# An xLSTM layer and a dense mixture of attention experts: values at the end of the cycle, rank 0's copies among the exponentials

### What does this kernel compute?

```python
x = x + xlstm(layernorm(x), W, b, input_bias, scale)      # gates, running max, scan, rms norm
# mixture, on layernorm(x):
h = relu(layernorm(x @ rW1.T + rb1) * ln_g + ln_b)
probs = softmax(h @ rW2.T + rb2)
tp, ti = top_k(probs, 2); tp = tp / tp.sum(-1, keepdims=True)
for each expert e:
    q, k, v = x @ qW[e].T + qb[e], ...                    # 16 heads of 8
    o = softmax(q @ k.T / sqrt(8)) @ v                    # per head, 256 x 256
    acc += (o @ oW[e].T + ob[e]) * gate[e]
x = x + acc
```

### What does the change do?

On TensorE the values of pair n - 2 move from behind the scores to the end of the cycle, and the router's parts that use `ps_v` ahead of the query and key projection. The turned probabilities get two half banks in PSUM (one for each half of a rank) and four buffers in SBUF instead of two. ScalarE copies rank 0 in two halves between its exponentials, and rank 1 after all of them. VectorE computes the factors of each rank by itself, and its orders and those of GpSimd follow; some parts of the router change banks.

```diff
@@ tiles
-        probT = [sb(f"probT{i}", [128, 1024]) for i in range(2)]
+        probT = [sb(f"probT{i}", [128, 1024]) for i in range(4)]
-        ps_t = ps("ps_t", [128, 1024])
+        ps_t = [ps(f"ps_t{i}", [128, 512]) for i in range(2)]
@@ GpSimd
             def cycle(b, p, q2, q1):
                 n = PAIRS * b + p
+                if q2 is not None and p == 0:
+                    rsqrt(rms, ms, "ms_ready", "rms_ready", q2)
                 if q2 is not None and p == 4:
                     norm_affine(q2)
-                if exists(n - 3):
+                if exists(n - 3) and p != 4:
                     summed(n - 3, (p - 3) % PAIRS, b if p >= 3 else b - 1)
                 if exists(n - 1):
-                    scaled(n - 1, (p - 1) % PAIRS, 0)
                     scaled(n - 1, (p - 1) % PAIRS, 1)
-                if q2 is not None and p == 0:
-                    rsqrt(rms, ms, "ms_ready", "rms_ready", q2)
+                if exists(n - 3) and p == 4:
+                    summed(n - 3, (p - 3) % PAIRS, b)
                 if q1 is not None and p == 0:
                     rsqrt(rs1, ve1, "ve1_ready", "rs1_ready", q1)
                 if q2 is not None and p == 1:
@@ -264,6 +264,7 @@
                     rsqrt(rs3, ve3, "ve3_ready", "rs3_ready", q2)
                 if q1 is not None and p == 4:
                     input_times_z(q1)
+                scaled(n, p, 0)
@@ ScalarE
-            def to_sbuf(n, r):
-                act.wait_ge(s["pT_ps"], 2 * n + r + 1)
-                act.activation(probT[r][:, :], ps_t[:, :], ACT.Copy).then_inc(s["pT_ready"], 1)
+            def to_sbuf(n, p, r, h):
+                act.wait_ge(s["pT_ps"], 4 * n + 2 * r + h + 1)
+                act.activation(probT[2 * (p % 2) + r][:, h * 512:(h + 1) * 512], ps_t[h][:, :], ACT.Copy).then_inc(s["pT_ready"], 1)
 
             def cycle(b, p, q2, q1):
                 n = PAIRS * b + p
-                if q2 is not None and p == 0:
-                    hidden_tokens(q2)
+                if q1 is not None and p == 1:
+                    normed_t(q1)
+                if q2 is not None and p == 2:
+                    routed_t(q2)
                 if q2 is not None and p == 6:
                     gate_exp(q2)
-                if q2 is not None and p == 7:
-                    tokens_in(q2)
-                for c in range(4):
-                    exp(n, p, 0, c)
-                exp(n, p, 1, 0)
-                exp(n, p, 1, 1)
-                exp(n, p, 1, 2)
+                exp(n, p, 0, 0)
+                exp(n, p, 0, 1)
                 if exists(n - 1):
-                    to_sbuf(n - 1, 0)
-                if q2 is not None and p == 2:
-                    routed_t(q2)
-                if q2 is not None and p == 4:
-                    router_hidden_t(q2)
-                exp(n, p, 1, 3)
+                    to_sbuf(n - 1, (p - 1) % PAIRS, 0, 0)
+                    to_sbuf(n - 1, (p - 1) % PAIRS, 0, 1)
                 if exists(n + 1):
                     k_evac(n + 1, (p + 1) % PAIRS)
-                if exists(n - 1):
-                    to_sbuf(n - 1, 1)
-                if q1 is not None and p == 0:
-                    normed_t(q1)
+                exp(n, p, 0, 2)
+                exp(n, p, 0, 3)
                 if q1 is not None and p == 1:
                     forget_input(q1)
                 if q1 is not None and p == 3:
                     output_z(q1)
+                if q2 is not None and p == 4:
+                    router_hidden_t(q2)
                 if q2 is not None and p == 6:
+                    tokens_in(q2)
                     choices_t(q2)
+                if q1 is not None and p == 7:
+                    hidden_tokens(q1)
+                for c in range(4):
+                    exp(n, p, 1, c)
+                if exists(n - 1):
+                    to_sbuf(n - 1, (p - 1) % PAIRS, 1, 0)
+                    to_sbuf(n - 1, (p - 1) % PAIRS, 1, 1)
 
@@ VectorE
-            def factors(n, p, b):
-
-                f = fac[:, (p % 2) * 8:(p % 2) * 8 + 8]
-                dve.wait_ge(s["probs_ready"], 8 * n + 8)
-                dve.reciprocal(f, den[:, (p % 2) * 8:(p % 2) * 8 + 8]).then_inc(s["rden_ready"], 1)
-                dve.wait_ge(s["rden_ready"], n + 1)
-                f4 = f.rearrange("p (r h t) -> p r h t", r=2, h=2)
-                g4 = gate[:, bass.ds(4 * b, 4)].rearrange("p (r o t) -> p r o t", r=2, o=1).to_broadcast([128, 2, 2, 2])
-                dve.tensor_tensor(f4, f4, g4, ALU.mult).then_inc(s["fac_ready"], 1)
+            def factors(n, p, r, b):
+
+                i = (p % 2) * 8 + 4 * r
+                f = fac[:, i:i + 4]
+                dve.wait_ge(s["probs_ready"], 8 * n + 4 * r + 4)
+                dve.reciprocal(f, den[:, i:i + 4]).then_inc(s["rden_ready"], 1)
+                dve.wait_ge(s["rden_ready"], 2 * n + r + 1)
+                g2 = gate[:, bass.ds(4 * b + 2 * r, 2)].rearrange("p (o t) -> p o t", o=1).to_broadcast([128, 2, 2])
+                dve.tensor_tensor(tile2(f), tile2(f), g2, ALU.mult).then_inc(s["fac_ready"], 1)
 
...
             def cycle(b, p, q2, q1):
                 n = PAIRS * b + p
+                if exists(n - 3):
+                    masked(n - 3, b if p >= 3 else b - 1)
+                if q2 is not None and p == 0:
+                    mean_square(q2)
+                if q1 is not None and p == 1:
+                    normed_in(q1)
+                maxes(n, p, 0)
                 if exists(n - 1):
-                    factors(n - 1, (p - 1) % PAIRS, b if p >= 1 else b - 1)
-                if p == 3 and exists(n - PAIRS):
-                    finished(b - 1)
-                if q2 is not None and p == 4:
-                    router_normed(q2)
+                    factors(n - 1, (p - 1) % PAIRS, 1, b if p >= 1 else b - 1)
+                if q2 is not None and p == 7:
+                    masks(q2)
+                maxes(n, p, 1)
+                if q2 is not None and p == 3:
+                    router_hidden(q2)
                 if q2 is not None and p == 5:
                     logits(q2)
-                maxes(n, p, 0)
-                maxes(n, p, 1)
-                if exists(n - 2):
-                    masked(n - 2, b if p >= 2 else b - 1)
-                if q2 is not None and p == 0:
-                    mean_square(q2)
+                if exists(n + 1):
+                    q_evac(n + 1, (p + 1) % PAIRS, b if p + 1 < PAIRS else b + 1)
+                if q1 is not None and p == 7:
+                    hidden(q1)
+                if exists(n + 1):
+                    v_evac(n + 1, (p + 1) % PAIRS)
                 if q1 is not None and p == 0:
                     moments_in(q1)
                 if q2 is not None and p == 1:
                     moments_mid(q2)
                 if q1 is not None and p == 2:
                     forget_chunks(q1, 0)
-                if q1 is not None and p == 3:
-                    scans(q1)
+                if q2 is not None and p == 3:
+                    router_moments(q2)
                 if q1 is not None and p == 4:
                     denominators(q1)
                     denominator_chunk(q1, 0)
@@ -658,35 +669,26 @@
                     choose(0, q2)
                 if q2 is not None and p == 6:
                     gates(q2)
-                if q2 is not None and p == 7:
-                    masks(q2)
-                if exists(n + 1):
-                    q_evac(n + 1, (p + 1) % PAIRS, b if p + 1 < PAIRS else b + 1)
-                if q1 is not None and p == 0:
-                    normed_in(q1)
-                if q2 is not None and p == 3:
-                    router_hidden(q2)
-                if q1 is not None and p == 5:
-                    denominator_chunk(q1, 2)
-                if q1 is not None and p == 7:
-                    hidden(q1)
-                if exists(n + 1):
-                    v_evac(n + 1, (p + 1) % PAIRS)
+                factors(n, p, 0, b)
                 if q2 is not None and p == 0:
                     residual(q2)
                 if q2 is not None and p == 1:
                     normed_mid(q2)
                 if q1 is not None and p == 2:
                     forget_chunks(q1, 2)
+                    scans(q1)
+                if p == 2 and exists(n - PAIRS):
+                    finished(b - 1)
                 if q2 is not None and p == 3:
-                    router_moments(q2)
+                    router_normed(q2)
                 if q1 is not None and p == 4:
                     denominator_chunk(q1, 1)
+                    denominator_chunk(q1, 2)
                 if q2 is not None and p == 5:
                     choose(1, q2)
                 if q1 is not None and p == 6:
+                    scan_c(q1)
                     denominator_chunk(q1, 3)
-                    scan_c(q1)
 
@@ TensorE
-                    if h == 0 and (r == 1 or exists(n - 1)):
-                        pe.wait_ge(s["pT_ready"], 2 * n + r)
```

(111 more changed lines are left out.)

### Where does the old version spend its time?

The page is one execution under the profiler, slowest core; times in us unless marked ns, Lnnn a source line. Parts: engine busy times, 40 slices in busy tenths (PEclk is TensorE's granted clock), DMA queues, the critical chain, the costliest instruction groups (busy, mean ns, idle before and its releaser), DMA issues.

```text
span 1221.9 us, 25029 instructions
## 1 busy us (share of the span) xinstructions
PE 1072.8 (88%) x8144; PEld 825.5 (68%) x8144; DVE 865.5 (71%) x1956; ACT 863.3 (71%) x2709; POOL 687.1 (56%) x784
## 2 busy tenths in 40 slices
PE   3489989898998989989998998989889898998997
PEld 2367766767676676766767676676766767676775
DVE  5667687686868767687686868767687786757543
ACT  2377678676876867678676877868678676867764
POOL 1256556554656656566554656646566564656554
PEclk9999999999999999999999999999999999999999
DMA  5000000000000000000000000000000000000000
GB/s 171 1 1 2 6 1 1 4 0 4 0 0 4 0 4 0 4 0 0 4 0 4 0 0 4 0 4 0 4 0 0 4 0 4 0 6 1 2 5 6
DMA packets 9470, 7.68 MB, mean 6 GB/s; under 512 B 1880, under 2 KB 8160, under 8 KB 9440
## 3 DMA queue, kind: packets, MB, share of 16 engines
q1 hardware_dynamic: 9008, 7.04, 1.7%
q10 hardware_dynamic: 432, 0.26, 0.1%
HBM read 5.20 MB, written 2.10 MB: 6 GB/s over the span
## 4 chain that ended last, share of the span: by engine, by line
PE 70%; DVE 12%; ACT 11%; issue 6%; POOL 1%; DMA 0%; DVEq 0%; POOLq 0%; ACTq 0%
PE ps_s L822 18%; PE ps_v L846 17%; PE ps_t L834 14%; ACT probT L368 6%; PE ps_m L861 5%; PE ps_m L805 5%; ACT prob L362 4%; PE ps_v L811 3%; PE ps_m L806 3%; DVE negmax L607 2%; DVE run_m L476 2%; PE ps_m L752 1%; DVE eq L562 1%; DVE q_m L596 1%; DVE mask L588 1%
## 5 line engine op out<-in xcount | busy, mean ns | idle before, releaser
L233 POOL TENSOR_TENSOR prob<-prob,fac 128x512 f32<-128x512 f32 x512 | 521.6, 1050 | 226.6 <-DVE fac L618 226.6
L362 ACT ACTIVATE prob<-ps_s,negmax 128x256 f32<-128x256 f32 x1024 | 471.4, 480 | 219.8 <-DVE negmax L607 219.8
L607 DVE TENSOR_REDUCE negmax<-ps_s 128x4 f32<-128x1024 f32 x256 | 301.5, 1219 | 100.5 <-PE ps_s L822 100.4
L368 ACT ACTIVATE probT<-ps_t 128x1024 f32<-128x1024 f32 x256 | 262.5, 1025 | 86.2 <-PE ps_t L834 74.6
L834 PE MATMUL ps_t<-ident,prob 128*128 128x128 f32 x2048 | 268.2, 274 | 55.8 <-ACT probT L368 54.8
L834 PEld LDWEIGHTS ps_t<-ident,prob 128*128 128x128 f32 x2048 | 231.6, 141 | 81.0 <-issue 66.3
L822 PE MATMUL ps_s<-k_m,q_m 64*128 64x256 f32 x2048 | 258.0, 392 | 1.8 <-issue 0.5
L846 PE MATMUL ps_v<-probT,v_m 128*64 128x256 f32 x2048 | 249.7, 386 | 0.2
L822 PEld LDWEIGHTS ps_s<-k_m,q_m 64*128 64x128 f32 x2048 | 189.5, 188 | 43.5 <-issue 23.9
L362 ACT ACTIVATION_READ_ACCUMULATOR prob<-ps_s,negmax 128x1 f32 x1024 | 218.3, 213 | 0.0
L846 PEld LDWEIGHTS ps_v<-probT,v_m 128*64 128x64 f32 x2048 | 135.4, 136 | 98.4 <-issue 42.1
(11 more groups left out here) (105 smaller groups left out, 863.9 us busy)
## 6 DMA issues: line engine op xcount, KB each, us to landing
out<-xs SPq DMA_DIRECT2D x16, 128.0 KB, 1.8
xs<-in_x SPq DMA_DIRECT2D x1, 768.0 KB, 10.0
q_w<-in_qW SPq DMA_DIRECT2D x1, 512.0 KB, 6.4
k_w<-in_kW SPq DMA_DIRECT2D x1, 512.0 KB, 7.3
v_w<-in_vW SPq DMA_DIRECT2D x1, 512.0 KB, 8.1
v_b<-in_vb SPq DMA_DIRECT2D x1, 512.0 KB, 7.6
o_w<-in_oW SPq DMA_DIRECT2D x1, 512.0 KB, 8.6
w_gates<-in_W ACTq DMA_DIRECT2D x1, 256.0 KB, 3.3
```

Source lines behind the costliest of these rows:

```text
L233: pool.tensor_tensor(pr, pr, bc(fac[:, u * 4 + 2 * h:u * 4 + 2 * h + 2], T), ALU.mult).then_inc(s["scaled_ready"], 1)
L362: act.activation(prob[u][:, c * T:(c + 1) * T], ps_s[r][:, c * T:(c + 1) * T], ACT.Exp, bias=negmax[:, u * 4 + c:u * 4 + c + 1], accum_out ...
L368: act.activation(probT[r][:, :], ps_t[:, :], ACT.Copy).then_inc(s["pT_ready"], 1)
L607: dve.tensor_reduce(negmax[:, u * 4:u * 4 + 4], ps_s[r][:, :].rearrange("p (c k) -> p c k", c=4), AX.X, ALU.max, negate=True).then_inc(s[" ...
```

### How long did it take before?

| what | before |
|---|---|
| time, median of 3 runs | 1,223.32 us (1,222.19 to 1,223.37) |
| profiled execution, its own time | 1,223.66 us |
| its span in the profile | 1,221.9 us |
| TensorE busy (matmul) | 1,072.8 us, 88% |
| VectorE busy | 865.5 us, 71% |
| ScalarE busy | 863.3 us, 71% |
| GpSimd busy | 687.1 us, 56% |
| granted TensorE clock, mean | 0.998 |

### What did the forecast say?

TensorE, busy 88% of the span, was taken as the bound: 1,223 less about 110 makes 1,113 us, and 30 to 45 us of new waiting gives about 1,150; predicted 1,148 us, 8 in 10 between 1,112 and 1,188.

### What happened to the run time?

The edit saved 2.6% of the run time.

| what | before | after |
|---|---|---|
| time, median | 1,222.76 us (1,220.99 to 1,223.37, 4 runs) | 1,191.07 us (1,190.25 to 1,192.14, 4 runs) |
| span of the profiled execution | 1,221.9 us | 1,190.0 us |
| TensorE busy | 1,072.8 us | 1,084.0 us |
| VectorE busy | 865.5 us | 968.6 us |
| ScalarE busy | 863.3 us | 873.6 us |

The ratio is 0.9744, with a 95% interval of 0.9727 to 0.9761: the kernel became faster by 2.6%, where 6% was forecast.

What follows compares the result with a forecast made beforehand.

Steps and rivals of the forecast that it cites:

- The waits that the change removes: TensorE's waits for ScalarE's copy (54.8 us) and behind router work (17.6, 17.5, 16.3 us), together 106 us, would go.
- The sum without new waits: A batch of 73.1 us would take 66 us without the old waits, making 1,113 us for the kernel.
- New waiting of 2 to 3 us a batch: New meeting points in pairs 6, 7, 1, 4 and 5 would cost that much, together 30 to 45 us.
- The gates in pair 6, 1.5 us: Gates after the value evacuation, seven small dependent operations of about 1.4 us, would add 1.5 us of waiting per batch.
- Pairs 1, 4, 5 and 7, at 0.3 to 0.7 us each: Possible losses: ScalarE's gate work (1), VectorE's work longer than TensorE's cycle (4, 5), hidden state between evacuations (7).
- The way to a slower kernel: ScalarE becomes the loop's chain; scores waiting 1 us more in each of 128 cycles make 1,278 us; slower 0.06.

### Why was the prediction right in direction and wrong in size?

**The waits that the change removes: right.** The prediction counted 106 us of TensorE's waiting, for ScalarE's copy out of the one transpose buffer and for the router's evacuations in the value bank. After the change 7 us of it are left. This is the cause of the faster kernel: with one part of it undone, the half banks' separate release, the wait for the copies came back by 41 us and the kernel took 1,210 us instead of 1,191, which is 19 of the 32 us gained. The router's waits, 51 us of the 106, went from the list of waits too; what time that part was worth by itself was not measured.

**The sum without new waits: about right.** A batch was forecast at 66 us once the old waits are gone. With the scaling on GpSimd left out, a batch measured 68.1 us, of which about 1 us is the wait for the gates.

**New waiting of 2 to 3 us a batch: the step that failed.** The prediction named five pairs in which the new orders would make TensorE wait, and said that together they would cost 2 to 3 us a batch; a batch of 71.3 us against 66 means 5.3 us. Its own terms, 1.5 us for the gates and 0.3 to 0.7 us for each of four pairs, add up to 2.7 to 4.3 us, which makes about 1,154 to 1,178 us and still not the 1,191 us measured. The term that it put at nothing is a collision between GpSimd and VectorE, and this is why the kernel gained 2.6% and not 6%. The change splits GpSimd's scaling by rank and starts rank 0's as soon as its factors are there; VectorE's order puts the choice of the second expert (pair 5) and the residual (pair 0) at just that place. Their operations stood still until a scaling operation ended: 1.03 and 0.96 us instead of 0.17 each for two steps of the choice, 1.40 and 1.03 us instead of 0.60 and 0.42 for the residual. What came behind them on VectorE, the masking of the values and the next input's normalisation, then kept TensorE waiting in the next pair.

Leaving nearly all of the scaling out took 3.2 us off the batch and gave 1,139 us, and VectorE's busy time fell by 106 us with the same operations. Holding the scaling back by one wait in each of those two pairs, with all the work kept, gave 1,166 us. Of the 78 us between the kernel's 1,191 us and the 1,113 us forecast without any new wait, 52 us went with the scaling (TensorE's idle time for the scaled probabilities themselves, 4.7 us, is among them), and 25 us could be had back by two waits. Of the 26 us that stay without the scaling the gates, which had been forecast, are about 14 (0.96 us in 15 batches); the rest was not traced to a cause.

The Trainium skill has this mechanism: its page "SBUF — State Buffer", section "Who interferes with whom", says that a VectorE instruction with two SBUF inputs contends with a GpSimd instruction that reads SBUF, and that one in a mode that uses both of VectorE's ports contends with GpSimd too: the shared port pair is held for a whole instruction while the other blocks. The traces here agree: operations on two SBUF tiles and the normalisation stood still until a scaling operation ended, while the maxima, which read PSUM, stayed at 1.22 us with the scaling and without it. The port itself, and the mode in which the normalisation ran, are not seen in any trace.

The sign was in the trace of the kernel before. Its timeline, GpSimd and VectorE in pair 3:

```profile
587.56 4.03 POOL L233 TENSOR_TENSOR prob<-prob,fac 128x512 f32<-128x512 f32 x4
...
590.77 1.36 DVE L476 TENSOR_TENSOR_SCAN run_m<-s_f,e_i 128x256 f32<-128x256 f32 x1
...
592.06 0.66 DVE L477 TENSOR_TENSOR_SCAN run_n<-s_f,e_i 128x256 f32<-128x256 f32 x1
```

The first scan starts beside the scaling and takes 1.36 us, the second starts when the scaling is over and takes 0.66 us. Without the scaling the two take 0.69 and 0.71 us. The prediction costed VectorE's orders as if each duration were fixed. In the kernel before, standing still already made some 43 of VectorE's 865.5 us, by this estimate: without the scaling the changed kernel's VectorE was busy for 862.2 us, and without the 40 us that splitting the factors added that would be 822 us. But there 284 of the scaling's 537 us ran beside the maxima and 60 us beside the masking of the values, which read PSUM and kept their 1.22 and 0.69 us; after the change it is 156 and 29 of 544 us, and more of the scaling runs beside operations that it holds up. Standing still rose from some 43 to 106 us, and the 63 us between are the ones by which VectorE's busy time grew beyond the split factors.

**The gates in pair 6, 1.5 us: right in kind, too large.** Moving them behind the value evacuation did make TensorE wait for the choices in every batch, 0.84 us in the batch looked at. The chain of seven small operations took 1.46 us (the forecast had 1.4, though seven steps 0.18 us apart make 1.3). But not all of it is waiting: TensorE's second turn of the probabilities ran beside the first 0.76 us of it. Without the scaling, where TensorE lost nothing earlier in that pair, the wait was much the same, 0.96 us.

**Pairs 1, 4, 5 and 7, at 0.3 to 0.7 us each: partly wrong.** Pair 1 was to lose a little to ScalarE's gate work; it became 1.4 us longer, and 1.55 us of its 10.27 us hung on the scaling. Pairs 4, 5 and 7 became 1.3, 0.5 and 0.4 us shorter; in the batch looked at TensorE had no listed wait in pairs 4 and 5, and one of 0.17 us in pair 7.

**The way to a slower kernel did not occur.** ScalarE, which must wait for the first turn between its exponentials, was to become the loop's chain if scores waited 1 us in each cycle. They waited 8.0 us for ScalarE in the whole run.

### What carries over to other kernels?

When work moves in time on one engine, list what will run beside it, and look in the trace for the same kind of operation with and without that neighbour; a short operation that takes much longer now and then, and then ends just when its neighbour's does, may have been standing still. Moving GpSimd's work to start earlier can cost more than it brings if VectorE has SBUF work of the critical path at that moment; two waits that hold GpSimd back until VectorE is through were worth 25 us here. And one late engine hides the lateness of another: a part that cost 41 us of waiting when undone cost only 19 us of time.

### What was not expected of the hardware?

GpSimd's scaling stretched even operations of 128x16 elements from 0.17 to 1.03 us; in these rows the delay goes by how long the neighbour's instruction is, not by how much the short one moves. Not all of VectorE's operations on SBUF felt it: the reciprocals of 128x64 elements, 70 of 128 of which ran in part beside a scaling operation, took 0.52 us on average with the scaling and without it, while the normalisation of the router's hidden state, 128x64 elements too, took 1.02 us with it and 0.31 us without. Over the whole run VectorE stood still for about 106 us of its 969 us of busy time, so a busy share of 81% overstated its work.

It went the other way too, where VectorE began first. The kernel after, end of pair 6:

```profile
603.74 0.69 DVE L497 TENSOR_TENSOR_SCAN run_c<-s_f,e_z 128x256 f32<-128x256 f32 x1
603.90 2.35 POOL L232 TENSOR_TENSOR prob<-prob,fac 128x512 f32<-128x512 f32 x2 [1.80 <-DVE fac L621]
```

The scan took what it takes without the scaling (0.68 us), and the two scaling operations, which began 0.16 us behind it, took 2.35 us instead of 2.04.
